# Attention in a fused transformer layer: loads of x and stores of y issued by ScalarE's queue

## What was changed

The functions that load x and store y move from SyncE's program into ScalarE's. ScalarE issues the first two loads ahead of the evictions; behind the exponential of block u it issues the store of block u-3 and the load of block u. The last two stores are issued behind the first round of gate and up. SyncE keeps the transposes and, from the feed-forward on, what it had. The wait for xt ahead of SyncE's first load falls away.

```diff
 def act_program(e):
+        def load_x(u):
+            if u >= NXR:
+                e.wait_ge(y_out[u % NXR], y_stores(u - NXR))
+                e.wait_ge(yb_out[u % NXR], y_stores(u - NXR))
+            e.dma_start(out=xr[u % NXR][:], in_=x_d.ap()[u // NT, (u % NT) * P:(u % NT + 1) * P, :]
+                        ).then_inc(xr_in[u % NXR], 16)
+
+        def store_y(u):
+            e.wait_ge(dve_nrm, u + 1)
+            e.dma_start(out=y_dram.ap()[u * P:(u + 1) * P, :], in_=xr[u % NXR][:]).then_inc(y_out[u % NXR], 16)
+
+        load_x(0)
+        load_x(1)
         for m in range(ND):
             evict(q_index(0, m), qT[0][:, m, :])
         for u in range(NU):
...
             e.activation(E[es][:, 0:w], PS[:, 0:w], AF.Exp, bias=nmax[:, u % 4:u % 4 + 1], scale=1.0,
                          accum_out=rs[:, u % 4:u % 4 + 1]).then_inc(act_exp, 1)
+            if u >= LAG + 1:
+                store_y(u - LAG - 1)
+            if u >= 2:
+                load_x(u)
+        store_y(NU - LAG - 1)
         for it in range(NIT):
+            if it == 1:
+                store_y(NU - 2)
+                store_y(NU - 1)
...
 def sp_program(e):
-        def load_x(u): ...
-        def store_y(u): ...
-        e.wait_ge(xt_in[0], 16)
         for u in range(NU):
-            load_x(u)
             transpose(u)
-            if u >= LAG:
-                store_y(u - LAG)
             if LEAD <= u < LEAD + 20:
                 y_piece(u - LEAD)
         e.wait_ge(pe_sc, NU)
         for r in range(20, 28):
             y_piece(r)
-        store_y(NU - 2)
         e.wait_ge(pe_att, NU)
         for r in range(28, NU - 1):
             y_piece(r)
-        store_y(NU - 1)
         y_piece(NU - 1)
```

More of the change, by code:

```diff
@@ L847, in sp_program @@
     def sp_program(e):
[L848 to L853, removed]
         def y_piece(r):
@@ L868, in transpose @@
             e.dma_start_transpose(ET[es][:, 0:t + 1, :], E[es][:, 0:(t + 1) * P]).then_inc(et_in[es], 16)
-        def store_y(u):
-            e.wait_ge(dve_nrm, u + 1)
-            e.dma_start(out=y_dram.ap()[u * P:(u + 1) * P, :], in_=xr[u % NXR][:]).then_inc(y_out[u % NXR], 16)
-        e.wait_ge(xt_in[0], 16)
         for u in range(NU):
-            load_x(u)
             transpose(u)
-            if u >= LAG:
-                store_y(u - LAG)
             if LEAD <= u < LEAD + 20:
```

## The computation

```python
q, k, v = x @ Wq, x @ Wk, x @ Wv          # x: [16, 2048, 1024]
scores = where(causal_mask, -inf, q @ k.T)
attn = softmax(scores * Wq.shape[1] ** -0.5)
x = layernorm(x + (attn @ v) @ Wo)
h = silu(x @ w_gate.T / 127) * (x @ w_up.T / 127)
x = layernorm(x + h @ w_down.T / 127)
```

## Where the time went without the edit

| what | before |
|---|---|
| median of three runs | 1413.53 us |
| profiled execution, its time | 1415.43 us |
| profiled execution, span of its slowest core | 1413.8 us |
| spans of the eight cores | 1405.5 to 1413.8 us |
| TensorE busy | 1381.6 us, 98% |
| VectorE busy | 833.7 us, 59% |
| ScalarE busy | 355.5 us, 25% |
| TensorE busy between 150 and 250 us (attention) | 99.47 of 100 us |
| TensorE busy between 350 and 450 us (attention) | 94.50 of 100 us |
| share of TensorE in the chain that ended last | 93% |

### One profiled run, no edit

The page is one execution under the profiler, slowest core; times in us unless marked ns, Lnnn a source line. Parts: engine busy times, 40 slices in busy tenths (PEclk is TensorE's granted clock), DMA queues, the critical chain, the costliest instruction groups (busy, mean ns, idle before and its releaser), DMA issues.

```text
span 1413.8 us, 19720 instructions; the slowest of 8 cores (1405.5 to 1413.8 us)
## 1 busy us (share of the span) xinstructions
PE 1381.6 (98%) x6367; PEld 633.1 (45%) x6496; DVE 833.7 (59%) x1332; ACT 355.5 (25%) x579; POOL 165.0 (12%) x217
## 2 busy tenths in 40 slices
PE   6999999999899999999999999999999999999998
PEld 2444444444344444444444444444444444444443
DVE  1104333333443556667787778777776677777775
ACT  1133222222222212233232322332223122222221
POOL 5001100011010147910000000000000000000000
PEclk9999999999999999999999999999999999999999
DMA  9946845568865659114244553554245955555552
GB/s 145 165 91 129 185 107 113 117 116 129 202 143 128 156 128 228 46 43 97 56 134 109 144 129 115 128 131 127 52 158 183 308 204 199 195 203 195 197 203 81
DMA packets 144323, 202.10 MB, mean 143 GB/s; under 512 B 74976, under 2 KB 110304, under 8 KB 141152
## 3 DMA queue, kind: packets, MB, share of 16 engines
q1 hardware_dynamic: 126944, 145.77, 34.2%
q0 software_dynamic: 17280, 55.06, 21.4%
HBM read 141.03 MB, written 78.12 MB: 155 GB/s over the span
## 4 chain that ended last, share of the span: by engine, by line
PE 93%; DMA 3%; DVE 2%; issue 1%; POOL 0%; ACT 0%; DVEq 0%; SPq 0%; POOLq 0%; ACTq 0%
PE PS L319 40%; PE PS L392 19%; PE PS L293 8%; PE PS L276 8%; PE PS L252 7%; PE PS L262 7%; PE PS L237 4%; DMA ET<-E 1%; DMA wk<-wkt 1%; DMA ybf<-xr 1%; DVE stats L508 0%; POOL wq L738 0%; DVE hs L661 0%; POOL wk L739 0%; DVE tmp L586 0%
## 5 line engine op out<-in xcount | busy, mean ns | idle before, releaser
L293 PE MATMUL PS<-v,ET 128*128 128x512 bf16 x529 | 122.3, 382 | 5.8 <-DMA ET<-E 5.0
L276 PE MATMUL PS<-xT,qT 128*128 128x512 bf16 (+3 forms) x631 | 122.4, 347 | 0.5
L252 PE MATMUL PS<-xT,A 128*128 128x512 bf16 x501 | 115.9, 383 | 1.7 <-DVE B L504 1.1
L262 PE MATMUL PS<-B,xT 128*128 128x512 bf16 x503 | 114.9, 379 | 0.5
L557 DVE TENSOR_TENSOR PS<-PS,maskb 128x128 f32<-128x128 f32 x32 | 9.6, 300 | 174.1 <-PE PS L276 174.1
L319 PE MATMUL PS<-ra,ws 128*128 128x512 bf16 x376 | 97.4, 379 | 0.6 <-DVE tmp L583 0.2
L319 PE MATMUL PS<-rb,wa 128*128 128x512 bf16 x377 | 97.7, 379 | 0.4
L319 PE MATMUL PS<-ys,wa 128*128 128x512 bf16 x377 | 97.5, 379 | 0.4
L319 PE MATMUL PS<-ra,wb 128*128 128x512 bf16 x377 | 97.5, 379 | 0.4
L319 PE MATMUL PS<-rb,ws 128*128 128x512 bf16 x376 | 97.5, 379 | 0.4
L319 PE MATMUL PS<-ys,wb 128*128 128x512 bf16 x376 | 97.5, 379 | 0.4
(11 more groups left out here) (116 smaller groups left out, 1800.7 us busy)
## 6 DMA issues: line engine op xcount, KB each, us to landing
hdram<-hst SPq DMA_DIRECT2D x48, 512.0 KB, 3.3
hb<-hdram SPq DMA_DIRECT2D x16, 1536.0 KB, 7.3
xr<-x SPq DMA_DIRECT2D x32, 512.0 KB, 4.1
ydram<-xr SPq DMA_DIRECT2D x32, 512.0 KB, 3.2
xd<-ydram SPq DMA_DIRECT2D x32, 512.0 KB, 7.4
out<-xd SPq DMA_DIRECT2D x31, 512.0 KB, 2.9
wdx<-wst POOLq DMA_DIRECT2D x12, 896.0 KB, 4.4
xT<-xt POOLq DMA_DIRECT2D x8, 1024.0 KB, 31.9
```

The source lines that it names most:

```text
L252: mm = e.matmul(bank(4 + (n + 1) % 2), A[:, dc, m * P:(m + 1) * P], xT[G % NXT][:, dc, :], start=dc == 0, stop=dc == ND - 1)
L262: mm = e.matmul(bank(4 + (n + 1) % 2), xT[(u // 4) % NXT][:, dc, c:c + P], B[:, dc, h * 512:(h + 1) * 512], start=dc == 0, stop=dc == ND - 1)
L276: mm = e.matmul(bank(c, w), q[:, dc, j * P:(j + 1) * P], xT[(4 * s + c) % NXT][:, dc, 0:w], start=dc == 0, stop=dc == ND - 1)
L293: mm = e.matmul(bank(b0 + h), ET[u % NE][:, k, :], V[(s * NT + k) % NV][:, h * 512:(h + 1) * 512], start=k == 0, stop=k == t)
```

## Timing with the edit

The kernel now needs 2.9% more time.

With the change the kernel takes 1457.58 us (median of 4 runs, lowest 1455.51), against 1416.64 us for the kernel before, run beside it: a ratio of 1.0293, 95% interval 1.0247 to 1.034. One execution of each kernel was in a slower state, at 1643.19 and 1517.88 us, and the ratio is of the other three. The change makes the kernel slower by about 41 us.

The account below looks back on a forecast made before the run. TensorE was taken to set the pace in attention. Some 22 blocks losing 3.1 us each, 68 us, plus a net 8 us for block 19, led to a forecast of 1490 us, range 1455 to 1530.

Parts of the forecast that it names:

- The mechanism: Attention, from block 3: ScalarE stands behind the exponential until the store lands; TensorE's third product waits for the first q eviction.
- the loss per ordinary block: Attention: ScalarE held about 5.6 us against 2.5 us of slack, losing 3.1 us in some 22 blocks, 68 us.
- SyncE's gap of 4.16 us: Kernel before: store issued at 183.50, next load at 187.66; taken as the store's flight in sizing ScalarE's hold.
- transfers in the way: Block 19: load held by transfers, ScalarE standing up to 14 us; against 5.03 us gained, plus reduced clock, net 8 us.
- blocks 16 and 17: Attention: they sit behind long products, so were left out of the some 22 losing blocks.
- The strongest way to the other side: Attention: store lands in 3 us, slack grows with causal row, stalls shrink to 20 us: 1434 us; within 2%, chance 0.06.
- The gain side: Block 19: the 5.03 us that TensorE waited for a transpose, set against ScalarE's stall there.

## Looking back

### Why the prediction was right in direction and mis-sized in its terms

The forecast was 1490 us, within 1455 to 1530; 1457.58 us came, at the low end of that range.

The mechanism was right, and it is the main cause of the outcome: with the change ScalarE issues the load of x behind the exponential, stands at it until the store into memory from the same buffer has landed, and is missing for the first eviction of q, on which TensorE waits 23.1 to 29.4 us on the eight cores where it waited 0 before. The proof is the run that kept store and load on ScalarE and only put the load behind the next block's evictions: 1425.52 us instead of 1457.58, ratio to the kernel before 1.0076 instead of 1.0293. The sum closes on a core with no other new wait: core 6 took 1406.2 us before and 1434.5 after, 28.3 more, of which 23.1 are these waits and 3.6 the slower matmuls right behind two of them. The Trainium skill, page "DMA: Bandwidth & Descriptors", section "Anatomy of one DMA — SWDGE (gpsimd) path", states that DMA engines do not wait on semaphores and that any such wait happens on the issuing sequencer before dispatch. The trace agrees for ScalarE, which stood 9.86 us between two of its instructions until a store had landed.

The term that failed is the loss per ordinary block. The prediction took ScalarE to be held 5 to 6 us from the end of the exponential, so that 22 blocks would lose 3.1 us each, 68 us. Measured on the slowest core, eight such blocks lose 6.8 us altogether. At the tenth row block, whose times the forecast used, ScalarE is held at most 1.88 us behind the exponential and not 5.6, and TensorE loses nothing. Two things were wrong in it:

- The wait has to be counted from the exponential's beginning. The store goes out 0.09 us after the exponential starts, so its flight runs beside up to 2 us of exponential. The later the row block, the longer the exponential and the attention product, and from the tenth block of a sequence on nothing is lost at all.
- The flight was read off SyncE's gap of 4.16 us between a store and the next load. That load waited for two stores, the f32 one and the bf16 one, which GpSimd issued 0.47 us after the f32 one, and 1.4 us of the gap were for the bf16 store (the view below). In the new order the bf16 store is a block old, and on the slowest core the gap is 2.76 to 3.48 us at all but one of the blocks with no load of xT under way. The one, 6.09 us, has two loads of weights begun 5 us before it, and costs TensorE nothing.

The view is SyncE's own waits in the kernel before, between 180 and 190 us: line waited at, releaser, total us, times, longest us.

```profile
SPq L850 <- DMA ydram<-xr: 2.3, 1, 2.3
SPq L851 <- DMA ybf<-xr: 1.4, 1, 1.4
```

The term that was too small is the one for transfers in the way. The prediction had one row block (19), net 8 us. Block 19 turned out ordinary, at 1.35 us. There are four long ones, blocks 4, 6, 16 and 18, in which GpSimd starts a 1 MB load of xT, the operand of the projections: 5.23, 4.89, 3.87 and 8.67 us on the slowest core, and behind each the next 16 matmuls take 5.15 to 6.27 us instead of 3.61, another 8.0 us at the reduced clock. With two of these loads moved ahead of attention the waits there fell to 1.11 and 0.56 us and the time to 1441.64 us. The prediction also held blocks 16 and 17 to be safe behind long attention products; block 16 was not, because its store took 11.5 us beside such a load. The two errors partly cancel (76 us forecast, 41 measured), so that the time still fell inside the range is partly luck.

The strongest way to the other side that the prediction named, a flight of 3 us with stalls shrinking to 20 us in all, is what the ordinary blocks did, and they lost still less, 6.8 us. What kept the time over 2% slower is, by the sum on the slowest core, the loads of xT: 30.7 us with the slow matmuls behind them.

The gain side, 5.0 us that TensorE waited for a transpose on one core of the kernel before, did come: in the profiled execution the longest such wait left on any core is 0.4 us. It is small beside the loss. Waits of 7.8 and 5.7 us on two cores at the start of the gate products, and what causes them, stay open: with the last two stores back on SyncE the wait was gone in the profiled execution, but the time, 1452.88 us, is not distinguishable from 1457.58.

### What to carry to other kernels

Before a DMA is moved to a compute engine's queue, look at what its issue waits for, not at what the issue costs: the engine that then stands is measured by what is behind it in its program. Here it was a load into a buffer whose store stood directly ahead, and moving the load behind the engine's next urgent work gave back three quarters of the loss. Size such a wait from the moment the transfer is issued, and separately for stretches in which another queue moves large blocks.

### What the runs showed of the hardware

- ScalarE's queue issued a store 0.09 to 0.10 us after the start of the exponential in front of it in most blocks (195.31 against 195.22, 361.03 against 360.94): here the issue of the store did not wait for the engine's running instruction to end.
- On the slowest core the same 512 KB store let the next load go 2.76 to 3.48 us later in ordinary blocks, 7.16 and 7.42 us later where a 1 MB load of xT had begun 5.4 and 6.2 us before, and 10.01 and 11.52 us later where one had begun 3.0 and 1.9 us before. The Trainium skill, page "DMA: Bandwidth & Descriptors", section "Issuing engines are not separate DMA queues", says that DMAs of all issuing engines interleave on the same 16 DMA engines; the trace agrees, as the store and the load of xT were issued by different engines.
